# Third cross attention: value products split around the row sums and norm products, the norm addition moved between the column sums, ScalarE's order changed

## What was changed

It reorders instructions; none is added or removed. PE: `weighted_values` is called in two parts, and `row_sums` and then `norms` stand between them, where before `norms` stood ahead of `row_sums` and both behind the whole of `weighted_values`. DVE: `evacuate_norms` stands ahead of the second `column_sums`. ACT: `second_log` of half 0 stands ahead of `log_columns`, and `root` of half 1 ahead of `columns`.

```diff
 ScalarE
                 over_deviation2(n - 6, u, live)
+                second_log(n - 2, u, 0, live)
                 log_columns(n - 3, v, live)
-                second_log(n - 2, u, 0, live)
+                root(n - 2, u, 1, live)
                 columns(n - 3, v, live)
-                root(n - 2, u, 1, live)
                 powers(n - 2, u, 0, live)
 VectorE
                 column_sums(n - 3, v, 0, live)
                 residual(n - 5, v, live)
+                evacuate_norms(n - 1, v, live)
                 column_sums(n - 3, v, 1, live)
-                evacuate_norms(n - 1, v, live)
 TensorE
-            def weighted_values(b, w, live):
+            def weighted_values(b, w, part, live):
                 if live(b):
-                    pe.wait_ge(vbd_ready, b + 1)
-                    pe.wait_ge(prob_ready, 2 * b + 2)
-                    wait(pe, oT_ready, b)
-                    for at, weights in ((0, vbd[w]), (P, nbd[w])):
+                    if part == 0:
+                        pe.wait_ge(vbd_ready, b + 1)
+                        pe.wait_ge(prob_ready, 2 * b + 2)
+                        wait(pe, oT_ready, b)
+                    at, weights = ((0, vbd[w]), (P, nbd[w]))[part]
...
-                    last.then_inc(pv_ready, 1)
+                    if part == 1:
+                        last.then_inc(pv_ready, 1)
...
                 output(n - 5, v, live)
-                weighted_values(n - 4, u, live)
+                weighted_values(n - 4, u, 0, live)
+                row_sums(n - 3, v, live)
                 norms(n - 1, v, live)
-                row_sums(n - 3, v, live)
+                weighted_values(n - 4, u, 1, live)
                 turn_x(n, u, live)
```

More of the change, by code:

```diff
@@ L1658, in row_sums @@
                     last.then_inc(rows_ready, 1)
-            def weighted_values(b, w, live):
+            def weighted_values(b, w, part, live):
                 if live(b):
-                    pe.wait_ge(vbd_ready, b + 1)
-                    pe.wait_ge(prob_ready, 2 * b + 2)
-                    wait(pe, oT_ready, b)
-                    for at, weights in ((0, vbd[w]), (P, nbd[w])):
[L1666 to L1669, removed]
-                    last.then_inc(pv_ready, 1)
+                    if part == 0:
[3 more added lines that the diff above has]
+                    at, weights = ((0, vbd[w]), (P, nbd[w]))[part]
+                    for j in range(HG):
+                        for g in range(G):
+                            last = nc.tensor.matmul(HEADS[32 * g:32 * g + 32, at:at + P], weights[:, HG * g + j, :],
+                                                    prob[w][:, HG * g + j, :], start=j == 0, stop=j == HG - 1)
+                    if part == 1:
+                        last.then_inc(pv_ready, 1)
             def output(b, w, live):
```

## The program it belongs to

```python
q, k, v = heads(x @ Wq.T), heads(ctx @ Wk.T), heads(ctx @ Wv.T)      # 16 heads of 8 channels
q2, k2 = sum(q * q, -1), sum(k * k, -1)
g = sqrt(max(q2[:, None] + k2[None, :] - 2 * q @ k.T, 0)) / 8
compat = (1 + g) ** -9
N_R, N_C = sum(compat, -1), sum(compat, -2)
K = N_R ** -0.5 * compat * N_C ** -0.5
weights = K / max(sum(K, -1), 1e-12)
x = x + (weights @ v, heads merged) @ Wo.T + bo
```

## The kernel as it stood

| | before |
|---|---|
| median of 3 runs | 4461.92 us (4461.86 to 4462.62) |
| the profiled execution: its time | 4463.79 us |
| the profiled execution: its span | 4461.9 us |
| share busy over the whole span: PE, DVE, ACT, POOL | 93%, 84%, 81%, 70% |
| mean granted TensorE clock, whole span | 0.964 |
| busy from 3940 to 4020 us (80 us in this layer): PE, DVE, ACT, POOL | 62.38, 68.42, 69.11, 36.87 us |
| granted clock from 3940 to 4020 us | 0.91 |

### Its profile

How to read it: one execution, slowest core, us unless ns; L and a number is a source line. 1 busy time by engine, 2 the same in 40 slices (tenths; PEclk the granted TensorE clock), 3 DMA queues, 4 the chain that set the end, 5 groups by cost and what they waited for, 6 DMA issues and landing times. The chain is left out here.

```text
span 4461.9 us, 151456 instructions
## 1 busy us (share of the span) xinstructions
PE 4151.8 (93%) x51003; PEld 2730.7 (61%) x51005; DVE 3759.0 (84%) x9029; ACT 3596.7 (81%) x12939; POOL 3144.2 (70%) x4201
## 2 busy tenths in 40 slices
PE   6949999999999999999999999999999999777885
PEld 3426656666666666666666666666666666445543
DVE  4779989888889889889889888889889886788497
ACT  6938868888888888888888888888888887688435
POOL 2522278888888888888788888888889886444262
PEclk8969999999999999999999999999999999899986
DMA  2000000000000000000000000000000000000000
GB/s 64 0 21 1 0 8 2 2 3 17 13 2 2 2 21 9 2 3 2 21 8 2 2 12 12 8 2 3 17 12 2 2 2 2 1 0 0 29 1 20
DMA packets 38631, 37.27 MB, mean 8 GB/s; under 512 B 11382, under 2 KB 30068, under 8 KB 37748
## 3 DMA queue, kind: packets, MB, share of 16 engines
q1 hardware_dynamic: 38004, 28.97, 2.3%
HBM read 26.86 MB, written 2.10 MB: 6 GB/s over the span
## 5 line engine op out<-in xcount | busy, mean ns | idle before, releaser
L2326 ACT ACTIVATE stack_prob<-ps,stack_shift_by 128x128 f32<-128x128 f32 x3072 | 1078.8, 377 | 2.3 <-DVE stack_shift_by L2448 1.7
L2254 POOL TENSOR_TENSOR stack_qk<-stack_qk,stack_rsin 128x512 f32<-128x512 f32 x768 | 968.8, 1272 | 42.5 <-DVE stack_rsin L2473 42.5
L2261 POOL TENSOR_TENSOR stack_qk<-stack_qk,stack_inv 128x512 f32<-128x512 f32 x768 | 793.3, 1044 | 221.8 <-ACT stack_inv L2345 221.8
L2646 PE MATMUL ps<-local_wqkv,stack_xsT 128*128 128x512 f32 x1536 | 799.9, 603 | 3.8 <-DVE stack_rsin L2473 2.0
L2268 POOL TENSOR_TENSOR stack_prob<-stack_prob,stack_rs 128x512 f32<-128x512 f32 x768 | 791.0, 1041 | 1.7 <-DVE stack_rs L2455 1.7
L2326 ACT ACTIVATION_READ_ACCUMULATOR stack_prob<-ps,stack_shift_by 128x1 f32 x3072 | 669.6, 218 | 1.4 <-issue 1.4
L2448 DVE TENSOR_REDUCE stack_shift_by<-ps 128x4 f32<-128x512 f32 x768 | 524.1, 682 | 77.4 <-PE ps L2725 72.5
L2473 DVE TENSOR_TENSOR stack_rsin<-ps,stack_sin_t 128x256 f32<-128x256 f32 x1536 | 572.0, 413 | 4.7 <-issue 4.7
L2462 DVE TENSOR_TENSOR stack_qk<-ps,stack_cos_t 128x512 f32<-128x512 f32 x768 | 525.3, 684 | 38.9 <-ACT stack_sq L2334 37.8
L2480 DVE TENSOR_REDUCE stack_ss<-stack_sq 128x8 f32<-128x512 f32 x768 | 513.5, 669 | 0.7 <-ACT stack_sq L2334 0.7
L2334 ACT ACTIVATE stack_sq<-ps 128x512 f32<-128x512 f32 x768 | 467.9, 609 | 57.0 <-PE ps L2646 49.9
(11 more groups left out here) (342 smaller groups left out, 8555.1 us busy)
## 6 DMA issues: line engine op xcount, KB each, us to landing
local_wqkv<-L_ffn_Wqkv SPq DMA_DIRECT2D x30, 256.0 KB, 2.7
local_wo<-L_ffn_Wo SPq DMA_DIRECT2D x6, 512.0 KB, 4.6
out<-quantised_res SPq DMA_DIRECT2D x8, 256.0 KB, 2.3
local_w<-L_ffn_W SPq DMA_DIRECT2D x6, 341.0 KB
local_wqkv<-L_ffn_Wqkv SPq DMA_DIRECT2D x1, 1536.0 KB, 6.2
early_L_decay<-c_decay SPq DMA_DIRECT2D x1, 1024.0 KB, 10.9
local_w<-L_ffn_W SPq DMA_DIRECT2D x12, 64.0 KB
load_raw<-L_ffn_w SPq DMA_DIRECT2D x8, 64.0 KB, 1.9
```

Source lines behind the costliest of these rows:

```text
L2254: nc.gpsimd.tensor_tensor(qk[w][:, j, :, :], qk[w][:, j, :, :], rsin[j % 2][:, :, :], ALU.add).then_inc(rot_ready, 1)
L2261: nc.gpsimd.tensor_tensor(qk[w][:, j, :, :], qk[w][:, j, :, :], bcast(inv[:, w, 8 * j:8 * j + 8].unsqueeze(2), [P, 8, LH]), ALU.mult).then ...
L2326: last = nc.scalar.activation(prob[w][:, g, j, :], ps[:, 4 + g % 2, j * P:(j + 1) * P], ACT.Exp, bias=shift_by[:, w, h:h + 1], accum_out=s ...
L2646: nc.tensor.matmul(proj_bank(j), xsT[w][:, :], wqkv[:, 512 * j:512 * j + 512], start=True, stop=True).then_inc(proj_ready, 1)
```

## Expected

A ring through PE, DVE and POOL, DVE nearly full, sets the pace: 8.8 us plus 2.0 us wait gives 10.8, taken as 11.4 us a step against 10.0. 1.4 us times about 30 steps is +42 us: 4504 us, between 4484 and 4532.

## Measured

New time over old: 1.0105, so slower.

The changed kernel took 4508.7 us in the median of 6 runs (4498.07 to 4513.82), the kernel before 4462.27 us (4458.60 to 4463.51). The ratio is 1.0105, with a 95% interval of 1.0094 to 1.0117: slower by 46 us. The profiled execution took 4504.79 us with a span of 4503.0 us, 41.1 us more than the span before.

The account below looks back on a forecast made before the run.

Parts of the forecast that it names:

- a ring of scores, DVE's floors to norm addition, and norm spreading: Loop through PE, DVE and POOL, said to set the pace at about 10.0 us a step; the change removes 1.21 us.
- the norm products would come too late: On PE, behind row sums released by the residual, they end near 4009.0; DVE idles 2.0 us in every step.
- the old wait for the scores: DVE's only regular wait before the change, 1.17 us a step; nothing left of it if scores hide behind the column sum.
- a step take 10.8 us: DVE's full sequence: 8.8 us of work and gaps plus 2.0 us of new wait, with scores hidden at the full clock.
- a mean step takes 11.4 us: Step length taken for the changed kernel, above 10.8 us because lower-clock scores return part of their wait.
- The 0.6 us: Allowance for lower-clock scores returning part of their wait, taking the step from 10.8 to 11.4 us.
- 1.4 us a step: Growth of each of about 30 steps, +42 us in all; least 0.8 us, or 2.4 us if the lower clock stays.
- ScalarE's later column factors: One 1.04 us operation later on ScalarE and after a later column sum, they reach the value blocks just in time.
- ScalarE's new order takes nothing off the cost: On ScalarE, the reordering was said to remove nothing from the forecast slowdown of +42 us.
- The way to the other side: If the residual did not hold the row sums: ring loses 1.21 us, score waits vanish, 4432 us; chance of faster 0.04.

## Afterwards

### Why the prediction was right

The main cause of the 46 us: PE now issues the norm products behind the row sums, the row sums wait for DVE's residual, and DVE's next instruction after the residual is now the norm addition, which needs the norm products. So DVE stands idle for about 1.9 us in every step of the full pipeline, 55.4 us in 27 times, a wait that was not there before. With the norm products alone put back ahead of the row sums, the kernel took 4453.05 us, 0.9966 of before, against 1.0105 for the whole change.

- That a ring of scores, DVE's floors to norm addition, and norm spreading sets the pace, with DVE nearly full in it: borne out. Moving the norm addition ahead of the second column sum and nothing else gave 4448.06 us, 0.9952 of before; DVE's waits for the scores, 31.5 us in 27 times before, were gone, and DVE was busy for 230.91 of 240 us.
- That the norm products would come too late, held by the row sums and these by the residual, with a wait of 2.0 us: 1.91 us at the full clock, 2.05 us in the mean, and up to 3.3 us where the row sums ran at the lower clock. With the residual moved ahead of the first column sum and nothing else changed, PE's wait before the row sums fell from 2.0 to 2.4 us down to 0.8 to 0.9 us, DVE's wait to 0.78 us and the kernel to 4460.56 us. From the residual's end to the start of the norm addition it was 1.91 us in both kernels. Both links of the chain are shown.
- That the old wait for the scores would vanish at the full clock and a step take 10.8 us: no wait, and 10.93 us. The 10.8 was a sum of 8.8 us of DVE's own work and gaps and 2.0 us of wait; measured are 9.02 and 1.91 us. In steps with scores at the lower clock a wait of 1.6 us came back, and the step took 12.93 us.
- That a mean step takes 11.4 us: 11.40 us over 30 steps. The fit is closer than the forecast deserves. The 0.6 us that it put on top of 10.8 us for the lower clock had no sum behind it. Steps at the lower clock added 0.47 us (14.2 us over 30 steps), and this miss and the one in the 10.8 us cancelled, which is luck. The number of such steps was not forecast at all, and other orders of the same work had far fewer.
- The increase was put at 1.4 us a step; it was 1.32 us, because the mean before was 10.09 and not 10.0 us. 30 x 1.32 is 39.6 us of the 41.1 us between the two profiled spans; the medians are 46 us apart. The full-clock step, longer by 1.46 us, makes 43.8 us over 30 steps, and the lower clock cost 4.2 us less than before, which leaves the 39.6. The range was stated as 4484 to 4532 us, while 24 and 72 us on top of 4462 us make 4486 and 4534; nothing hangs on it.
- That ScalarE's later column factors would reach the value blocks just in time: 0.2 us of wait, once. That ScalarE's new order takes nothing off the cost: it did not. It was given no cost either. On the kernel before it has none (ratio 1.0001 with this part alone). Within the change it is open: with ScalarE's old order there the ratio was 1.0077 (1.0055 to 1.0099), 12 us less than with the new one, and the step at the full clock was the same 10.93 us.
- The way to the other side, a ring without the second column sum, was put at 4432 us, 30 us less. The two kernels that have it, the change with the norm products back ahead of the row sums and the kernel before with DVE's move alone, took 4453.05 and 4448.06 us, against 4468.74 us for the kernel before on that chip: 16 and 21 us less. In their profiles, which are of executions 5 and 13 us faster than these medians, the full-clock step falls by only 0.2 to 0.3 us, from 9.47 us. About 17 of the 25 us that the layer gains there come from another side: the steps with scores at the lower clock, every second one before, are gone.

What the prediction left unsaid is that the parts do not add up. PE's order alone cost 13 us and DVE's move alone gave 21 us; the two together, without ScalarE's part, cost about 37 us (4496.93 us against 4459.72 us for the kernel before on the same chip). The second column sum used to stand between residual and norm addition. In the kernel before it only lengthened the ring; with PE's new order alone it fills the wait all but 0.78 us, and DVE's move takes it out of there.

The share of busy time alone does not tell this. In the 240 us from 3860 to 4100 us DVE's busy time fell from 207.16 to 181.53 us, because fewer steps of the same work fit in; that DVE is idler is seen, but not what it waits for. The Trainium skill, in "Perfetto Trace Analysis", section "Optimization Strategy", says to look for the gaps on the most-contended engine and for the semaphore that ends them; this trace agrees, the gap being the 1.91 us of DVE before the norm addition, ended by the norm products on PE.

### What to carry to other kernels

When an operation is moved earlier on its own engine, look at what produces its input and at everything issued ahead of that producer: an engine that works in order passes on each wait of the instructions in front. Here two moves met in one chain that leaves DVE and comes back to it: DVE's residual, PE's row sums, PE's norm products, DVE's norm addition. With PE's move alone a column sum still lay in DVE's wait as cover. A product that feeds the ring belongs ahead of one that waits for a shared bank to be read.

### What the runs showed of the hardware that was not expected

In the kernel before, the clock of the scores alternates from step to step over most of the layer: 9.47 us at the full clock, 11.02 us with the scores at the lower one. Of its 32 sequences, 16 have scores whose first eight products take over 1.8 us, where the full clock gives 1.14 us. With only DVE's move, which shortens the step to about 9.2 us, 3 are left, all at the start of the layer. With only PE's order, which lengthens the full-clock step to 10.3 us and gives PE an idle 2.2 us before the row sums in every step, 2 are left, at the start as well. With the whole change there are 9, with an idle time before the row sums of 2.0 to 2.4 us; with ScalarE's old order in it there are 3, with 1.5 to 1.7 us in most steps, and three times the row sums ran at the lower clock instead. So neither the length of the step nor this one idle time tells by itself when the clock falls; PE's work is the same in all of them and only its place in the step differs. What decides it was not isolated. It makes such totals hard to size: the kernel with PE's order alone and the one with the earlier residual took 13 and 1 us more than the kernel before, where 30 and 13 had been forecast from their full-clock steps.
